# Issuing a graph network's edge scatters outside the blocks that ranked them

**Trace summary.** The page is one execution under the profiler, slowest core; times in us unless marked ns, Lnnn a source line. Parts: engine busy times, 40 slices in busy tenths (PEclk is TensorE's granted clock), DMA queues, the critical chain, the costliest instruction groups (busy, mean ns, idle before and its releaser), DMA issues. The chain is left out here.

```text
span 11363.0 us, 113972 instructions
## 1 busy us (share of the span) xinstructions
PE 7439.6 (65%) x32472; PEld 5905.3 (52%) x32472; DVE 6038.7 (53%) x17050; ACT 2345.9 (21%) x5596; POOL 6028.1 (53%) x6164
## 2 busy tenths in 40 slices
PE   6873284177775588836777477788639657776637
PEld 4552164155554488735666335566527545555424
DVE  8994486288987322241222246777631245554466
ACT  0330010011111255410122021244212111111101
POOL 2777477577772177707777306777510147775000
PEclk9675555578877777868889688888769877777768
DMA  2331031366665111834333602222723234448000
GB/s 70 93 93 36 10 131 57 79 199 197 196 192 101 32 23 22 20 56 120 105 106 104 50 9 62 54 54 54 41 80 110 81 95 109 109 109 87 8 4 25
DMA packets 478953, 903.72 MB, mean 80 GB/s; under 512 B 173805, under 2 KB 290696, under 8 KB 477582
## 3 DMA queue, kind: packets, MB, share of 16 engines
q0 software_dynamic: 277568, 621.62, 27.5%
q1 hardware_dynamic: 200772, 274.87, 8.3%
HBM read 827.17 MB, written 68.88 MB: 79 GB/s over the span
## 5 line engine op out<-in xcount | busy, mean ns | idle before, releaser
L601 POOL DMA_INDIRECT ee_rows<-e_table,net_mr_data x1000 | 1007.8, 1008 | 773.9 <-POOLq L1757 459.2
L601 POOL DMA_INDIRECT ge_rows<-g_table,net_mr_data x1000 | 955.4, 955 | 489.6 <-issue 302.6
L935 POOL DMA_INDIRECT ce_rows<-c_table,net_mr_data x1000 | 946.9, 947 | 322.5 <-issue 212.6
L419 POOL DMA_INDIRECT main_slots<-em_load,em_where x784 | 815.7, 1040 | 455.6 <-issue 259.4
L601 POOL DMA_INDIRECT ae_rows<-a_table,net_mr_data x752 | 720.5, 958 | 304.6 <-issue 227.1
L601 POOL DMA_INDIRECT be_rows<-b_table,bx_br_data x728 | 692.9, 952 | 286.8 <-issue 220.4
L958 PE MATMUL ce_part_ps<-ce_rows,net_eye 125*125 125x256 f32 x2000 | 589.3, 460 | 359.7 <-DMA ce_rows<-c_table,net_mr_data 359.6
L958 PEld LDWEIGHTS ce_part_ps<-ce_rows,net_eye 125*125 125x125 f32 x2000 | 453.9, 233 | 493.3 <-DMA ce_rows<-c_table,net_mr_data 405.8
L419 POOL DMA_INDIRECT gat_slots<-eg_load,eg_where x512 | 519.8, 1015 | 306.2 <-issue 171.5
L649 PE MATMUL ge_to_act<-ge_rows,net_eye 125*125 125x256 f32 x2000 | 591.0, 461 | 10.4 <-ACT ge_part L725 7.0
L649 PE MATMUL ee_to_act<-ee_message,net_eye 125*125 125x256 f32 x2000 | 563.5, 445 | 49.1 <-DVE ee_part L806 47.4
(11 more groups left out here) (1006 smaller groups left out, 18208.7 us busy)
## 6 DMA issues: line engine op xcount, KB each, us to landing
em_key_row<-main_keys SPq DMA_DIRECT2D x98, 512.0 KB
f_w<-in_L_ffn_W_dram SPq DMA_DIRECT2D x40, 1024.0 KB, 5.1
eg_key_row<-gat_keys SPq DMA_DIRECT2D x64, 512.0 KB
ce_rows<-c_table,net_mr_data POOLq DMA_INDIRECT x1000, 2.8
ee_rows<-e_table,net_mr_data POOLq DMA_INDIRECT x1000, 2.6
ge_rows<-g_table,net_mr_data POOLq DMA_INDIRECT x1000, 2.8
main_slots<-em_load,em_where POOLq DMA_INDIRECT x784
b_own_rows<-bx_kept SPq DMA_DIRECT2D x100, 125.0 KB
```

Of the source, the lines that this page charges most:

```text
L419: pool.indirect_dma_start(edge["slots"], bass.IndirectOffsetOnAxis(ap=where[:, c:c + 1], axis=0), load[:, c, :], None).then_inc(scattered, 16)
L601: pool.indirect_dma_start(rows[n][:, s, :], None, table, bass.IndirectOffsetOnAxis(ap=data[:, g, s, 0:1].bitcast(I32), axis=0)).then_inc(g ...
L935: pool.indirect_dma_start(rows[:, g % RING, s, :], None, table, bass.IndirectOffsetOnAxis(ap=data[:, g, s, 0:1].bitcast(I32), axis=0)).the ...
```

**Old kernel.**

| what | value |
|---|---|
| measured time, median of 3 | 11332.1 us |
| span of the profiled execution | 11363.0 us |
| VectorE busy | 6038.7 us (53%) |
| GpSimd busy | 6028.1 us (53%) |
| TensorE busy | 7439.6 us (65%) |
| `main_slots` scatters, 784 | 815.7 us busy, 455.6 us idle before them |
| `gat_slots` scatters, 512 | 519.8 us busy, 306.2 us idle before them |

**Computes.**

```python
edge_index = jnp.stack([src, dst])                       # 100,000 edges: "main"
xn = _layernorm(x)
x = x + L0_gnn(xn, edge_index, ...) + L0_mix(xn)         # edge pass "ae", then dense blocks
x = x + L0_ffn(_layernorm(x), ..., L0_ffn_edge_index)    # 65,536 edges: "gat"
# inside L0_ffn: attention over the second edge list gives the experts' gates
e = leaky_relu(a_src[src] + a_dst[dst])
ee = exp(e - segment_max(e, dst)[dst])
alpha = ee / segment_sum(ee, dst)[dst]
agg = segment_sum(h[src] * alpha, dst)                   # -> scores, top 2 of 4 experts
# layers 1 to 3 use edge_index again
```

**Modification.** The scatters move into a class that keeps a counter and one semaphore per list, so that they can be issued in any later block. The ranking block of main issues 70 of its 98 groups (560 columns). The first block of gat's sort issues 60 more, the second 44, and the third the last 120, waits until all 784 have landed, and then issues 27 of gat's 64 groups (216 columns). VectorE copies the last 296 columns of gat to a buffer that outlives the sort. They are issued in edge_rows (24), in the edge pass (one after the gathers of two groups in three, from group 4 on), in the blocks behind it (8, 6, 22, 20, 6, 72, 24, 12), and the rest in the turn block before gat's edge_rows, which waits until all have landed. A record of gat becomes 2 floats wide where it was 4.

```diff
+class Scatters:
+    def __init__(self, k, edge, name, late):
+        self.edge, self.J, self.next, self.late = edge, edge["J"], 0, late
+        self.cut = self.J - late
+        if late:
+            self.late_load, self.late_where = k.sb(f"{name}_late_load", [128, late, edge["wide"]]), k.sb(f"{name}_late_where", [128, late], I32)
+        self.landed = k.own_sem(f"{name}_landed")
...
+    def keep_late(self, dve):
+        if self.late:
+            dve.drain()
+            dve.tensor_copy(self.late_load[:, :, :], self.load[:, self.cut:self.J, :])
+            dve.tensor_copy(self.late_where[:, :], self.where[:, self.cut:self.J])
+
+    def go(self, pool, n, late=False):
+        for c in range(self.next, min(self.next + n, self.J)):
+            where, of = (self.late_where[:, c - self.cut:c - self.cut + 1], self.late_load[:, c - self.cut, :]) if late else (self.where[:, c:c + 1], self.load[:, c, :])
+            pool.indirect_dma_start(self.edge["slots"], bass.IndirectOffsetOnAxis(ap=where, axis=0), of, None).then_inc(self.landed, 16)
+            self.next = c + 1
+
+    def finish(self, pool, late=False):
+        self.go(pool, self.J, late)
+        pool.wait_ge(self.landed, 16 * self.J)
...
 # first block of a sort, GpSimd
+                    if before is not None:
+                        before.go(pool, others[0])
 # second block of a sort
+                @block.gpsimd
+                def _(pool):
+                    if before is not None:
+                        before.go(pool, others[1])
 # third block of a sort
+                    mine.keep_late(dve)
 
                 @block.gpsimd
                 def _(pool):
-                    for i in range(GROUPS):
+                    if before is not None:
+                        before.finish(pool)
+                    for i in range(groups):
                         pool.wait_ge(placed, i + 1)
                         pool.nop(nofuse=True)
-                        for u in range(STREAMS):
-                            c = i * STREAMS + u
-                            pool.indirect_dma_start(edge["slots"], ..., load[:, c, :], None).then_inc(scattered, 16)
-                    pool.wait_ge(scattered, 16 * J)
+                        mine.go(pool, STREAMS)
...
 # edge pass, GpSimd, behind the 8 gathers of group g
+                    if between is not None:
+                        between(pool, g)
...
+            def between(pool, g):
+                if g >= 4 and g % 3:
+                    late.go(pool, 1, late=True)
...
+                tile_norm(nc, X, A, "b_norm", pool_work=late.go_late(12))
+                turn_rows(nc, A, XT, const, "b_turn", send=inner.load, pool_work=lambda pool: late.finish(pool, late=True))
...
+                        sort_edges(nc, main, ..., "em", start, early, inv_deg, send=start.load_x, groups=70)
+                            sort_edges(nc, gat, ..., "eg", DenseMix(start), late, clear=(share, spans, cleared), groups=27, others=(60, 44), before=early)
+                edge_rows(nc, main, const, "mr", send=start.load_queries, pool_work=late.go_late(24))
```

More of the change, by code:

```diff
@@ L103, in shares, with edge_list @@
     return [(to[0:WIDE], of[0:WIDE]), (to[WIDE:parts], of[WIDE:parts])]
-def edge_list(nc, k, name, G, J):
+def edge_list(nc, k, name, G, J, wide):
     def kept(n, shape):
@@ L113, in edge_list, with room, go_late, sort_edges @@
     room = G * NP * SLOTS
-    return dict(G=G, J=J, room=room, starts=k.sb(f"{name}_starts", [128, T]), slots=kept("slots", (room + 128 * J, 4)),
+    return dict(G=G, J=J, wide=wide, room=room, starts=k.sb(f"{name}_starts", [128, T]), slots=kept("slots", (room + 128 * J, wide)),
                 keys=kept("keys", (J, 128)), tiles=kept("tiles", (J, 128)), nodes=kept("nodes", (1, G * NP + 2)),
                 fresh=kept("fresh", (G, NP)), ending=kept("ending", (G, NP)), first=kept("first", (1, G)))
-def sort_edges(nc, edge, src, dst, attr, E, const, name, beside, inv_deg=None, clear=None, send=None):
+class Scatters:
[5 more added lines that the diff above has]
+        self.landed = k.own_sem(f"{name}_landed")
+    def room(self, k):
+        self.load, self.where = k.sb("load", [128, self.J, self.edge["wide"]]), k.sb("where", [128, self.J], I32)
+    def keep_late(self, dve):
[8 more added lines that the diff above has]
+            self.next = c + 1
+    def go_late(self, n):
+        return lambda pool: self.go(pool, n, late=True)
+    def finish(self, pool, late=False):
+        self.go(pool, self.J, late)
+        pool.wait_ge(self.landed, 16 * self.J)
+def sort_edges(nc, edge, src, dst, attr, E, const, name, beside, mine, inv_deg=None, clear=None, send=None, groups=None, others=(0, 0), before=None):
     J, G, room = edge["J"], edge["G"], edge["room"]
@@ L132, in sort_edges @@
         sb, sem = k.sb, k.sem
-        load = sb("load", [128, J, 4])
+        load, where = mine.load, mine.where
         key, tile_f, loc, bad = sb("key", [128, J]), sb("tile_f", [128, J]), sb("loc", [128, J]), sb("bad", [128, J])
-        where = sb("where", [128, J], I32)
         totals, wide = sb("totals", [T, STREAMS, 128]), sb("wide", [T, 128])
@@ L148, in sort_edges @@
             whole, mask, spare = j.sb("whole", [128, J], I32), j.sb("mask", [128, J], I32), j.sb("spare", [128, J], I32)
-            pad = j.sb("pad", [128, G * SLOTS, 4])
+            pad = j.sb("pad", [128, G * SLOTS, edge["wide"]])
             turned = j.sb("turned", [128, 2, BLOCKS, 128])
@@ L335, in sort_edges @@
             came = [j.sem(f"came{n}") for n in range(3)]
-            scattered = j.own_sem("scattered")
             hot_ready, copied, looked, updated, ranked, picked_all, placed = (j.sem(n) for n in ("hot_ready", "copied", "looked", "updated", "ranked", "picked_all", "placed"))
@@ L410, in _, with edge_rows @@
                     pick(GROUPS - 1)
+                    mine.keep_late(dve)
                 @block.gpsimd
                 def _(pool):
-                    for i in range(GROUPS):
+                    if before is not None:
+                        before.finish(pool)
+                    for i in range(groups):
                         pool.wait_ge(placed, i + 1)
                         pool.nop(nofuse=True)
-                        for u in range(STREAMS):
-                            c = i * STREAMS + u
-                            pool.indirect_dma_start(edge["slots"], bass.IndirectOffsetOnAxis(ap=where[:, c:c + 1], axis=0), load[:, c, :], None).then_inc(scattered, 16)
-                    pool.wait_ge(scattered, 16 * J)
+                        mine.go(pool, STREAMS)
 def row_tiles(k, edge, name):
     G = edge["G"]
-    edge["data"] = k.sb(name + "_data", [128, G, SLOTS, 4])
+    edge["data"] = k.sb(name + "_data", [128, G, SLOTS, edge["wide"]])
     edge["rel"], edge["last"] = k.sb(name + "_rel", [128, G]), k.sb(name + "_last", [128, G])
     edge["tile_of"], edge["d0"] = k.sb(name + "_tile", [128, G], I32), k.sb(name + "_d0", [8, G])
-def edge_rows(nc, edge, const, name, send=None):
+def edge_rows(nc, edge, const, name, send=None, pool_work=None):
     G = edge["G"]
@@ L475, in _ @@
                 pool.iota(at_i[:, :], pattern=[[NP, G]], base=0, channel_multiplier=0).then_inc(counted, 1)
+                if pool_work is not None:
+                    pool_work(pool)
             @block.tensor
@@ L519, with edge_pass @@
 BLOCK = 4
-def edge_pass(nc, edge, table, kind, H, dv, row_width, per_target, scores, acc, const, name, ring, more=(), lent=None, lent_whole=None, lent_top=None, tops=False, beside=None, inner=None, send=None):
+def edge_pass(nc, edge, table, kind, H, dv, row_width, per_target, scores, acc, const, name, ring, more=(), lent=None, lent_whole=None, lent_top=None, tops=False, beside=None, inner=None, send=None, between=None):
     G, data, ids = edge["G"], edge["data"], edge["tile_of"]
@@ L1214, in along, with beside_pool, _, on_vector @@
     return row.unsqueeze(0).to_broadcast([parts] + list(row.shape))
-def on_vector(nc, name, steps, loads=(), stores=(), roots=(), send=None):
+def beside_pool(block, pool_work):
+    if pool_work is not None:
+        @block.gpsimd
+        def _(pool):
+            pool_work(pool)
+def on_vector(nc, name, steps, loads=(), stores=(), roots=(), send=None, pool_work=None):
     with Scope(nc, name) as k:
@@ L1231, in on_vector @@
         with nc.Block() as block:
+            beside_pool(block, pool_work)
             @block.sync
@@ L1258, in _, with tile_norm @@
                     act.activation(at, at, ACT.Sqrt).then_inc(given, 1)
-def tile_norm(nc, x, out, name, width=D, gain=None, shift=None, eps=1e-5, groups=1, add_to=None, tiles=T, square=None):
+def tile_norm(nc, x, out, name, width=D, gain=None, shift=None, eps=1e-5, groups=1, add_to=None, tiles=T, square=None, pool_work=None):
     G = groups
     if G == 1 and width == D and tiles == T:
-        return row_norm(nc, x, out, name, gain, shift, eps, add_to)
```

(58 more changed lines are left out.)

**Outcome.** The edit saved 3.5% of the run time.

The changed kernel takes 10931.5 us, the median of 4 runs (10924.6 to 10940.7), where the kernel before takes 11332.7 us. The ratio is 0.9647, with a 95% interval of 0.9633 to 0.966: 401 us less. The forecast was 10932 us, range 10880 to 11010.

The account below looks back on a forecast made before the run. It took GpSimd's scatter issue to bound the tails and the edge pass, with gat's third block ending just after VectorE. Terms: -290 + 58 - 233 + 45 + 14 + 6 = -400, so 10932 us, range 10880 to 11010.

Parts of the forecast that it names:

- The tails: End of main's and gat's third blocks, where GpSimd alone issues scatters: moving them saves 290 and about 233 us.
- Gat's first block: First block of gat's sort: 60 scatters at 1.26 us need 75 us, room for about 18, so +58 us.
- The edge pass: Late scatters make a group 10.9 us where it took 10.5, over 121 groups, so +45 us.
- The dense blocks: Blocks behind the edge pass: mostly longer than their shares of late scatters, with only 6 us added for contention.
- contention: In the dense blocks: +6 us.
- the last turn block: Turn block before gat's edge_rows: with 21 scatters and the landing it overruns by about 14 us.
- the narrower record: Gat's record made narrower: about nothing, as for the copy to the late buffer.
- the strongest way to a slower kernel: TensorE's granted clock falls from 0.79 to 0.50 in the edge pass and the next: about 11500 us; slower: 0.02.

**Why the prediction was right, and which of its terms were not.**

**The main cause.** Before the change, VectorE had finished ranking at 973.5 us for the main list and at 1886.9 us for gat, and stood idle for 321 and 252 us while GpSimd alone issued the rest at 1.28 us a scatter. (Ranking is the third block of each sort; its scatters are the indirect DMAs that write the ranked edges.) With the scatters moved these idle times are 32 and 9 us. The stretch up to gat's sort is 290 us shorter and gat's third block 240 us: 530 us gained. 62 of them are lost in gat's first block and 75 beside the edge pass and the blocks behind it. With only the record narrower and all scatters back in their own blocks the ratio was 0.9992 (0.9982 to 1.0002), so the gain is not the record's.

**The tails.** For the end of each tail the forecast took -290 and -233 us; the traces show -290 and -240. It counted what GpSimd still had to issue in each third block (560, and 120 + 216) at the rate seen beside ranking, 1.38 us each, and compared that with VectorE's 462 us in gat's. That step held: the block took 470 us. The 7 us come from the other side of the difference: the forecast took 243 us for what GpSimd added after VectorE, which is the start of the last scatter, while VectorE waited 251.5 us for the next block. That wait fell to 8.9, and ranking itself took 2 us longer. With only main's scatters spread and all of gat's back in their own block, the same count gave 848 us and the block took 850, and the kernel was 100 us faster (ratio 0.991). With only gat's spread it was 176 us faster (0.9844). Both together bring about 400, more than the 276 of the two alone: the 147 us in which GpSimd idles when only gat's are spread are where main's last 120 columns go (151 us at 1.26), and when only main's are spread they lengthen gat's tail instead.

**Gat's first block.** The forecast was +58: 75 us of scatters at 1.26 us with room for 18. It grew by 62. The sum had nothing for the 5 us between the last scatter and the next block. Moving 46 of the 60 to the blocks behind it brought the block from 89.7 to 28.5 us and the kernel from a ratio of 0.9647 to 0.9617.

**The edge pass.** The forecast was right that GpSimd becomes its limit: it issues 159 indirect DMAs in 200 us, without a pause. The size missed: 45 us forecast, 25 between the traces of the two kernels. With those 81 scatters left out the ratio was 0.9625, again 25 us less. On one other chip the pass took 1454.6 us with them and 1423.0 and 1424.3 without, 31 us. The step that failed took 10.5 us as the time of a group of 8 gathers before, from one window with 152 issues in 200 us, and charged 0.4 us to each of 121 groups (which by itself gives 48, not 45). From the first gather of one group to that of the next it was 10.7 us over 100 groups in the middle of the pass, and 10.95 with the scatters, so 0.24 us a group. In the last 14 groups a group took 13 us before and 12.8 after: there the extra scatters met room.

**The dense blocks.** The forecast was 6 us for contention, as "the dense blocks are mostly longer than their shares"; they grew by 35. The step that failed is the price of a scatter there. At 1.26 us each, the 20 and 24 scatters of the two norm blocks would have fitted into blocks of 31.4 and 38.3 us. But five scatters lasted 6.6 to 7.1 us, each held by one of the five VectorE operations over 6400 columns (6.83 us each), so GpSimd finished last there: the blocks grew to 39.6 and 50.2 us. With those 44 scatters left out they took 31.7 and 38.4 us and the ratio was 0.963 (0.9614 to 0.9647, where the change has 0.9633 to 0.966). The other 14 us lie mostly at the ends of blocks. 8 are in the block behind the pass, which had 8 scatters: the next block began 8.0 us after the last of them, while a large load of X was under way, where before the change, with the same load, it began 0.4 us after VectorE. Another 3 are at the end of the expert block, where the next began 4.2 us after VectorE and not 1.3, though the last scatter had been issued 3 us before VectorE ended. What exactly held these ends was not tested.

The Trainium skill, page "SBUF — State Buffer", section "Who interferes with whom", says that a VectorE instruction with two SBUF inputs contends with a GpSimd instruction that reads SBUF; the same page's section "Summary: rules for kernel authors" adds that the second one to issue fully blocks until the first finishes. The trace agrees: the five held scatters had been started during operations with both inputs in SBUF, while 49 scatters of the edge pass that started during 2.28 us products with one input in PSUM lasted 0.99 us. The section "Who interferes with whom" also reports that `tensor_tensor` did not stall a DMA, and infers as the reason that descriptor generation needs the write interface. Here it stalled the indirect scatters in five cases of five, and the measurement decides. The page's section "A bandwidth-pool intuition that's wrong (but worth ruling out)" gives about 115 ns from the end of the VectorE operation, there a `tensor_copy`, for a DMA that was blocked. Here a held scatter ended 820 to 830 ns after the operation, most of a whole scatter's 958.

**Behind gat's sort.** The forecast gave the last turn block +14 (measured +15) and the narrower record nothing; the stretch that reads gat's slots back became 9 us shorter, of which 6 are its issue (two loads of 12.2 us in all before, 6.6 after).

**The forecast's luck.** The total came within 1 us, more than its terms earned. The pass was 20 us too dear and the dense blocks 29 too cheap; the third block gave 7 more, the first block cost 4 more and the read-back gave 9. These cancel. What had been named as the strongest way to a slower kernel, a granted clock that falls from 0.79 to 0.50 in the pass once the pauses are gone, did not happen: it was 0.80.

**What to carry to other kernels.**

When an engine issues work that only a much later stage reads, count what it still has to issue when the others finish and move just that much, but fill each later block only up to its own slack: 60 scatters in a 28 us block cost 62 us, and 14 cost 3 at most. Two such moves are not additive when one opens the room that the other fills, so undo each alone before crediting either. Before putting GpSimd's DMAs beside VectorE, look there for long operations with both inputs in SBUF, and count a scatter under one of those at that operation's length.

**What the runs showed of the hardware.**

- A scatter's issue took 0.96 us plus 0.30 us, alone or in a row of others (0.99 us between gathers). One that started during a 6.83 us VectorE operation with two SBUF inputs lasted until 0.82 to 0.83 us after its end. The same happened at the one 3.42 us operation of that kind in edge_rows, where a scatter lasted 3.73 us. Statistics and reduce operations, with one input, held none, and neither did the 2.28 us products of the edge pass with one input in PSUM (49 scatters, 0.99 us each).
- Where the scatters ended a block, the next began 2.3 and 2.5 us after the last of them in the norm blocks, 8.0 us in the block behind the edge pass, 5 us in gat's first block and 9 us in the third blocks, though the block itself held no explicit wait for the landings. With GpSimd idle for 147 us before the end of a third block, the next began 1.2 us after VectorE.
- Taking the pauses out left the granted clock of the stages behind them as it was: 0.52 in gat's ranking in either kernel, 0.79 in the edge pass before and 0.80 after. In both tails before it was 0.50, with TensorE idle.
